# ScalarE normalises x and copies the values out in the second projections, PE adds the values' bias, and PE's wait for the output weights stands later

**Profiler page.** The page is one execution under the profiler, slowest core; times in us unless marked ns, Lnnn a source line. Parts: engine busy times, 40 slices in busy tenths (PEclk is TensorE's granted clock), DMA queues, the critical chain, the costliest instruction groups (busy, mean ns, idle before and its releaser), DMA issues. The chain is left out here.

```text
span 1229.5 us, 18943 instructions
## 1 busy us (share of the span) xinstructions
PE 930.4 (76%) x6570; PEld 439.1 (36%) x6570; DVE 597.6 (49%) x2007; ACT 791.4 (64%) x1186; POOL 360.0 (29%) x333
## 2 busy tenths in 40 slices
PE   4737964770799999999999999988599458577750
PEld 4624752330122222222222223323366346255650
DVE  7488667883002444434445162424342415385557
ACT  2133341552799999999999999874555535555640
POOL 6222442553200000000000000315774743553743
PEclk9767987885799999999999999999799769798775
DMA  3000006556911212121211121357864534465741
GB/s 96 1 1 1 1 1 147 140 148 182 333 53 52 69 52 69 51 68 51 65 40 61 51 69 52 89 137 226 173 141 153 178 99 148 140 193 128 153 127 51
DMA packets 90016, 122.58 MB, mean 100 GB/s; under 512 B 9486, under 2 KB 54287, under 8 KB 89810
## 3 DMA queue, kind: packets, MB, share of 16 engines
q1 hardware_dynamic: 76048, 92.92, 24.7%
q0 software_dynamic: 12448, 27.81, 10.4%
q10 hardware_dynamic: 1442, 0.86, 0.3%
HBM read 74.76 MB, written 46.79 MB: 99 GB/s over the span
## 5 line engine op out<-in xcount | busy, mean ns | idle before, releaser
L1472 ACT ACTIVATE s_e<-s_ps 128x1024 f32<-128x1024 f32 x512 | 487.0, 1025 | 30.7 <-PE s_ps L1621 29.7
L1634 PE MATMUL s_acc<-s_e,s_v 128*32 128x512 f32 x2048 | 274.1, 607 | 0.1
L1621 PE MATMUL s_ps<-s_q,s_k 64*128 64x512 bf16 x1024 | 196.0, 389 | 51.5 <-ACT s_e L1472 23.2
L1106 POOL DMA_INDIRECT x_in<-x_tokens,rows_of x72 | 71.8, 997 | 510.9 <-DVE rows_of L1265 455.6
L1621 PEld LDWEIGHTS s_ps<-s_q,s_k 64*128 64x128 bf16 x1024 | 49.2, 93 | 321.8 <-ACT s_e L1472 274.1
L2065 ACT ACTIVATE e_ht<-e_pn,ln_hid 128x288 f32<-128x288 f32 x192 | 86.1, 505 | 50.8 <-PE e_pn L1961 36.3
L1947 PE MATMUL e_ph<-w,e_xt 128*32 128x512 f32 x576 | 85.3, 639 | 36.6 <-ACT x_res L2032 16.6
L1977 PE MATMUL e_py<-w,e_ht 128*96 128x128 f32 x768 | 110.2, 294 | 2.3 <-issue 2.3
L1977 PEld LDWEIGHTS e_py<-w,e_ht 128*96 128x96 f32 x768 | 99.0, 180 | 3.3 <-issue 3.3
L1106 POOL DMA_INDIRECT e_ya<-y_rows,take x64 | 64.8, 1013 | 34.3 <-issue 29.9
L1961 PE MATMUL e_pn<-ident,e_hs 128*128 128x128 f32 x216 | 42.6, 316 | 41.9 <-DVE e_hs L2121 20.7
(11 more groups left out here) (423 smaller groups left out, 1440.2 us busy)
## 6 DMA issues: line engine op xcount, KB each, us to landing
s_k<-stack_k SPq DMA_DIRECT2D x32, 512.0 KB, 4.3
h_rows<-e_hs SPq DMA_DIRECT2D x54, 256.0 KB
s_q<-stack_q SPq DMA_DIRECT2D x32, 256.0 KB, 2.8
w<-in_w SPq DMA_DIRECT2D x1, 6144.0 KB, 22.0
h_rows<-x_res SPq DMA_DIRECT2D x18, 256.0 KB
y_rows<-e_ys SPq DMA_DIRECT2D x24, 192.0 KB
stack_q<-b_parts SPq DMA_DIRECT2D x8, 384.0 KB, 4.3
stack_k<-b_parts SPq DMA_DIRECT2D x6, 384.0 KB, 4.3
```

The lines of the kernel that those rows point to most:

```text
L1106: nc.gpsimd.indirect_dma_start(dst, None, rows, bass.IndirectOffsetOnAxis(ap=idx, axis=0), compute_op=op).then_inc(R["landed"][k % FLIGHT] ...
L1472: nc.scalar.activation(E[g % 4][:, 2 * pair:2 * pair + 2, :], pS[pair][:].rearrange("p (a s) -> p a s", a=2), ACT.Exp, scale=SCALE).then_i ...
L1621: last = nc.tensor.matmul(pS[pair][:, a * CH:(a + 1) * CH], K[c % 2][rows, pair, j * P:(j + 1) * P], Q[c % 2][rows, pair, :], start=True, ...
L1634: last = nc.tensor.matmul(acc[hu % 2][32 * h:32 * h + 32, :], V4[c % 2][:, j, h, :], E[g % 4][:, h, :], start=j == 0, stop=j == TB - 1)
```

**Old kernel.**

- time, median of 3: 1232.77 us (1232.11 to 1234.89)
- the profiled execution: 1231.2 us, span 1229.5 us
- busy over the span: PE 76%, ACT 64%, DVE 49%, POOL 29%
- second projections: from 189.8 to 304.3 us of the span
- DVE busy in 230 to 250 us: 18.18 of 20 us
- ACT busy in 230 to 250 us: 6.99 of 20 us
- PE busy in 230 to 250 us: 11.63 of 20 us
- matmuls of one chunk's values (L959, 8 records): 1.05 us at a high clock, 1.91 us at a low one
- first exponential of the scores: 314.15 us
- exponentials (L1472), x512: 487.0 us busy, idle before them 30.7 us

**Task.**

```python
x = x + _layernorm(_L0_attn_ref(_layernorm(x), ...))     # attention over channels
x = x + _layernorm(_L0_ffn_ref(_layernorm(x), ...))      # ternary feed-forward
x = x + _layernorm(_L1_attn_ref(_layernorm(x), ...))     # 16 heads, rotary
x = x + _layernorm(_L1_ffn_ref(_layernorm(x), ...))      # 24 experts, top 2

def _L1_attn_ref(x, Wq, bq, Wk, bk, Wv, bv, Wo, bo):
    def proj(W, b):
        y = jnp.einsum('bsd,ed->bse', x, W) + b
        return y.reshape(B, S, HEADS, HEAD_DIM).transpose(0, 2, 1, 3)
    q, k, v = proj(Wq, bq), proj(Wk, bk), proj(Wv, bv)
    q = _apply_rope(q, cos, sin) * scale
    k = _apply_rope(k, cos, sin)
    attn = jax.nn.softmax(jnp.einsum('bhsd,bhtd->bhst', q, k), axis=-1)
    out = jnp.einsum('bhst,bhtd->bhsd', attn, v)
    out = out.transpose(0, 2, 1, 3).reshape(B, S, HIDDEN)
    return jnp.einsum('bsd,ed->bse', out, Wo) + bo
```

**Change tried.** In the second projections DVE no longer writes the normalised x: it computes `-mean / deviation` for the batch (one operation of 128x8), and ACT writes `scale * x + bias` for the eight tiles. ACT also copies the values from PSUM to `v_all`, before its first operation of the step `w` = 1 of the chunk; DVE did it with the bias added. The bias is now a matmul of one row of ones by the row of biases ahead of each value matmul, into the same accumulation. In the scores PE's wait for the three output weights moves from before the first score to the end of the first half block.

```diff
--- before.py
+++ after.py
@@ -689,7 +689,7 @@
         ok = sb("b_ok", [HEADS, 2])
         pad = sb("b_pad", [32, 2 * L], BF16)
         st = sb("b_st", [P, T, 6])
-        mean, v128, r1, t1, t2 = (sb(f"b_s{i}", [P, T]) for i in range(5))
+        mean, v128, r1, t1, t2, nmr = (sb(f"b_s{i}", [P, T]) for i in range(6))
         pT = [pb("b_pt0"), pb("b_pt1")]
         pA = [pb("b_pa0"), pb("b_pa1")]
         pB = [pb("b_pb0"), pb("b_pb1")]
@@ -701,7 +701,7 @@
              "r_done", "mid_done", "lo_done", "sq_done", "n_mm", "n_read", "v_mm", "v_read", "m2_done", "sh_done",
              "m_done", "pad_done", "pad_out", "pad_in", "sh_out", "ok_done", "ok_mm"))
         part_out = [sem(f"b_part_out{i}") for i in range(4)]
-        vs = sem("b_vec")
+        vs, nmr_done = sem("b_vec"), sem("b_nmr_done")
         slot = lambda i: 2 * (i // 4 % 2) + i % 2
         part = lambda i, n: parts[:, slot(i), n, (i // 2 % 2) * CH:(i // 2 % 2 + 1) * CH]
         block = ctx.enter_context(nc.Block())
@@ -769,6 +769,18 @@
                 act.wait_ge(zt_mm, k + 1)
                 nc.scalar.copy(ZT[:, k * CH:(k + 1) * CH], pT[k % 2][:]).then_inc(zt_done, 1)
 
+            def normed(b):
+                act.wait_ge(nmr_done, b + 1)
+                for t in range(b * TB, (b + 1) * TB):
+                    z = nc.scalar.activation(Z[:, t, :], X[:, t, :], ACT.Identity, bias=nmr[:, t:t + 1],
+                                             scale=r1[:, t:t + 1])
+                z.then_inc(z_done, 1)
+
+            def value(k):
+                act.wait_ge(v_mm, k + 1)
+                nc.scalar.copy(R["V"][:, (k // 2) * NQ:(k // 2 + 1) * NQ, 4 * (k % 2):4 * (k % 2) + 4, :],
+                               pV[:].rearrange("p (t n e) -> p n t e", t=4, n=NQ)).then_inc(v_read, 1)
+
             def shift(b):
                 act.wait_ge(m2_done, b + 1)
                 nc.scalar.activation(m2[:], m2[:], ACT.Sqrt).then_inc(m_done, 1)
@@ -783,6 +795,7 @@
                 nc.scalar.copy(part(i, 1), r[:, i % 2, :]).then_inc(mid_done, 1)
 
             std(0)
+            normed(0)
             zt(0)
             for k in range(NCH):
                 if k % 2 == 0 and k // 2 + 1 < B:
@@ -791,6 +804,8 @@
                     zt(k + 1)
                 for w in range(2):
                     i = 2 * k + w
+                    if w == 1:
+                        value(k)
                     act.wait_ge(q_done, i + 1)
                     if i >= 8 and i % 4 < 2:
                         act.wait_ge(part_out[slot(i)], (i // 8) * 6 * 16)
@@ -804,6 +819,8 @@
                         norms(i - 2)
                     if i % 4 == 2 and i >= 6:
                         shift(i // 4 - 1)
+                    if i % 4 == 1 and i // 4 + 1 < B:
+                        normed(i // 4 + 1)
             mid(2 * NCH - 1)
             norms(2 * NCH - 2)
             norms(2 * NCH - 1)
@@ -846,11 +863,8 @@
                 tb = slice(b * TB, (b + 1) * TB)
                 v.wait_ge(std_done, b + 1)
                 c.run(nc.vector.reciprocal(r1[:, tb], r1[:, tb]))
-                for t in range(b * TB, (b + 1) * TB):
-                    z = nc.vector.tensor_scalar(Z[:, t, :], X[:, t, :], mean[:, t:t + 1], r1[:, t:t + 1],
-                                                ALU.subtract, ALU.mult)
-                    if t % TB == TB - 1:
-                        z.then_inc(z_done, 1)
+                nc.vector.scalar_tensor_tensor(nmr[:, tb], mean[:, tb], -1.0, r1[:, tb], ALU.mult,
+                                               ALU.mult).then_inc(nmr_done, 1)
 
             def rotate(i):
                 k, w = i // 2, i % 2
@@ -863,14 +877,6 @@
                 nc.vector.scalar_tensor_tensor(tb_[:, i % 2, :], pB[i % 2][:], bab[:, 2 * w + 1:2 * w + 2],
                                                cs[:, 1, t0:t0 + CH], ALU.add, ALU.mult).then_inc(ab_read, 1)
 
-            def value(k):
-                v.wait_ge(v_mm, k + 1)
-                nc.vector.tensor_tensor(
-                    R["V"][:, (k // 2) * NQ:(k // 2 + 1) * NQ, 4 * (k % 2):4 * (k % 2) + 4, :],
-                    pV[:].rearrange("p (t n e) -> p n t e", t=4, n=NQ),
-                    bv[:].rearrange("p (n e) -> p n e", n=NQ).unsqueeze(2).broadcast_to([P, NQ, 4, 32]),
-                    ALU.add).then_inc(v_read, 1)
-
             def remainder(i):
                 v.wait_ge(hi_done, i + 1)
                 if i >= 2:
@@ -897,15 +903,12 @@
             normed(0)
             v.wait_ge(w_in, 6 * 16)
             rotate(0)
-            value(0)
             for i in range(2 * NCH):
                 b = i // 4 + 1
                 if i % 4 == 0 and b < B:
                     stats(b)
                 if i + 1 < 2 * NCH:
                     rotate(i + 1)
-                    if i % 2 == 1:
-                        value((i + 1) // 2)
                 remainder(i)
                 if i % 4 == 1 and b < B:
                     normed(b)
@@ -956,8 +959,9 @@
                         if k >= 1:
                             pe.wait_ge(v_read, k)
                         for j in range(4):
+                            mm(pV[:, j * P:(j + 1) * P], R["ones"][0:1, :], bv[0:1, :], start=True, stop=False)
                             last = mm(pV[:, j * P:(j + 1) * P], ZT[:, (4 * k + j) * P:(4 * k + j + 1) * P], wv[:],
-                                      start=True, stop=True)
+                                      start=False, stop=True)
                         last.then_inc(v_mm, 1)
                     if w == 1 and k + 1 < NCH:
                         transposes(k + 1)
@@ -1700,8 +1704,9 @@
                             late_products(nc, pe, R, OT, k, i, pX[0])
                     if unrolled:
                         routes(k, g)
-
-            pe.wait_ge(w_in, 48)
+                    if first and g == G - 1:
+                        pe.wait_ge(w_in, 48)
+
             over_halves(pe, half)
             av(HB - 1, False, G - 2)
             av(HB - 1, False, G - 1)
```

**Outcome.** Change in run time: +1.6%.

| | before | after |
|---|---|---|
| time, median | 1232.48 us (1224.27 to 1239.54, 10 runs) | 1251.80 us (1245.72 to 1256.30, 10 runs) |
| ratio after to before | | 1.0156, 95% interval 1.0122 to 1.0190 |
| profiled execution, span | 1231.2 us, 1229.5 us | 1249.8 us, 1248.0 us |
| first statistics of the projections to first key load of the scores | 114.9 us | 136.4 us |
| first key load to first score matmul | 8.7 us | 5.1 us |

A forecast was written before the change was run, and what follows sets the result against it. The prediction took the sync queue's stack transfers to end the projections and ScalarE's exponentials to pace the scores. From 1232.8 us, minus 4.0 (scores' start) and minus 0.9 (projections) gave 1227.9 us, range 1222.5 to 1231.5.

The forecast's parts named there:

- PE's wait for the gate weights gave way to the wait for the first keys, minus 4.0 us: Start of the scores: PE could start near 309.4 instead of after the gate weights at 313.50, minus 4.0 us whole.
- Normalising on ScalarE lengthens the chain, plus 3.2 us: Projections: normalising on ScalarE, with extra operation and handoff, costs about 0.8 us, four times, plus 3.2 us.
- less overlap of VectorE with GpSimd gives back 1 us: Projections: VectorE overlaps less with GpSimd, minus 1 us.
- Six value copies leave VectorE's path, minus 3.6 us: Projections: six value copies ahead of the sync queue's tail leave VectorE's path, 0.6 us apart each, minus 3.6 us.
- The bias matmuls fall mostly beside VectorE's work, plus 0.5 us: Projections: the queue of bias matmuls on PE falls mostly beside VectorE's work, plus 0.5 us.
- the strongest way to the other side: Projections: doubled small matmuls with PE last in all six add 6 to 11 us, about 1237 us; chance of slower 0.06.
- The sync queue issues its transfers without a break to the end of the projections, so only the start of that tail counts.: End of projections: stack transfers issue nearly without a break from 270.18; only what brings that point forward counts.

**Why the prediction was wrong.**

The forecast was 1227.9 us in a range of 1222.5 to 1231.5 us; the change took 1251.8 us against 1232.5 us before, a ratio of 1.0156. "The projections" below are the stretch from their first statistics to the first key load of the scores; their length is read from one traced execution of each kernel. **The main cause is the bias matmuls of one row that alternate with value matmuls of 128 rows.** The same kernel with the same 32 bias matmuls laid over 128 rows took 1230.5 us (ratio 0.9993, interval 0.9962 to 1.0024), and its projections 112.9 us instead of 136.4 us. In the traces the 16 matmul records of a chunk of 512 rows (an f32 matmul shows as two) took 1.95 us in it and 3.4 us in the changed kernel, both at the high clock. With the bias matmuls taken out, and so the bias left out, the projections took 113.0 us. So without the alternation of row counts the excess of 23.5 us is gone. The additional matmuls as such cost nothing that the traces show; the times (0.9993 with them over 128 rows, 0.9958 with interval 0.9916 to 1.0000 without them) leave room for a few us. How the 23.5 us come about beyond the matmuls' own time is shown only in part (below).

Step by step:

- *PE's wait for the gate weights gave way to the wait for the first keys, minus 4.0 us.* Right in the trace: from the first key load to the first score 5.05 us pass instead of 8.74 us, minus 3.7 us, and the scores keep their length (509.7 against 510.1 us). With this part alone, the trace had minus 4.2 us; the times of that kernel were too scattered to show it (ratio 0.9997, interval 0.9960 to 1.0034).
- *Normalising on ScalarE lengthens the chain, plus 3.2 us, and less overlap of VectorE with GpSimd gives back 1 us.* Right in sign, too small: 2.2 us net against 5.5 us, by which it lengthened the projections with VectorE still copying the values; the 1 us wasn't measured by itself. The eight operations take 3.19 us as read from the other stage, but ScalarE also waits for the batch's scalars at that place in its order (10.7 us in all), and the casts behind it come late to VectorE, whose wait for them grew from 4.0 to 14.0 us. The forecast counted neither. With the copies on ScalarE too and no bias matmuls, the wait for scalars fell to 4.2 us and that for casts stayed at 13.9 us, while the projections came down to 113.0 us; so the first of the two fits the loss better, but neither is shown as its cause.
- *Six value copies leave VectorE's path, minus 3.6 us.* Right in sign, too small: without bias matmuls, the copy on ScalarE made the projections 7.4 us shorter than the copy on VectorE with the bias added. The two misses cancel: forecast plus 3.2, minus 1 and minus 3.6 is minus 1.4 us, and measured is minus 1.9 us (114.9 to 113.0). That this part of the sum came out is luck.
- *The bias matmuls fall mostly beside VectorE's work, plus 0.5 us.* **This step failed**, in the price and in the place. Even as the strongest way to the other side the forecast had priced them at 1.05 us more per chunk at the high clock. They took a chunk's values from 1.05 to 3.4 us, 2.3 us more, and PE was busy with the values for 35.3 us instead of 10.7 us. VectorE's slack could not hold that: its wait for PE's products went from 12.5 to 47.8 us. The price assumed that a small matmul costs what its neighbours of 128 rows had cost. Between matmuls of 128 rows the next load starts 0.11 us after the last one, beneath the running matmul; at a change between one row and 128 rows it starts 0.30 us after, at the same moment as the record of its own matmul. The 0.19 us more are about the length of a load (0.18 to 0.19 us).
- *The sync queue issues its transfers without a break to the end of the projections, so only the start of that tail counts.* This held only while its inputs came faster than it issues. From the first transfer of that tail to the first key load it was 34.6 us before (270.18 to 304.77) and 43.8 us after (281.82 to 325.59), because the queue ran dry twice, for 5.5 and 4.2 us.

What PE does more isn't by itself the loss. With the copy of values on VectorE, the one-row bias matmuls gave PE 19.8 us more to do and cost 5.9 us of projections (120.4 to 126.3); with the copy on ScalarE, 25.2 us more to do and 23.4 us (113.0 to 136.4). Two things go with the larger loss. One is the clock: for the same 242 matmul records of the projections PE was busy 92.2 us at a mean granted clock of 0.69 in the changed kernel, and 83.7 us at 0.74 with the copy on VectorE. The other is a ring that the timeline shows: PE can't write a chunk's values before ScalarE has copied the last chunk's, ScalarE comes to that copy only behind the next transpose, which PE makes behind its value matmuls, and sometimes behind a square root that waits for VectorE. Here it is in the trace of the changed kernel:

```profile
239.60 0.80 PE L963 MATMUL b_pv<-b_wv,b_zt 128*128 128x128 f32 x2
...
245.53 0.59 ACT L770 COPY b_zt<-b_pt 128x512 f32<-128x512 f32 x1 [3.09 <-PE b_pt L937]
...
247.13 1.02 PE L957 MATMUL b_pb<-b_zt,b_wab 128*128 128x512 f32 x2
...
249.21 0.74 DVE L895 TENSOR_SCALAR b_m<-b_n,b_kmax 16x1024 f32<-16x1024 f32 x1
...
249.98 1.06 ACT L786 ACTIVATE b_m<-b_m 16x1024 f32<-16x1024 f32 x1 [1.84 <-DVE b_m L895]
...
250.95 0.56 ACT L781 COPY v_all<-b_pv 128x512 f32<-128x512 f32 x1
...
251.56 0.48 PE L962 MATMUL b_pv<-b_bv,ones 1*128 1x128 f32 x2 [3.41 <-ACT v_all L781]
...
252.39 0.79 PE L962 MATMUL b_pv<-b_bv,ones 1*128 1x128 f32 x2
```

PE stands 3.4 us for a copy of 0.56 us whose input had been ready since 240.4, and 0.8 us after it resumes the granted clock falls from 1.00 to 0.50 (2.4 to 1.2 GHz) and its pairs take 0.79 us. The ring's share isn't settled. A wait for the copies alone isn't the loss: with the bias over 128 rows PE still waited 5.3 us for them, with no bias matmuls 3.8 us, and the projections were 113 us. With ScalarE's copy moved ahead of the transpose's, PE's waits of 8.9 us were gone and the projections took 123.4 us in the traced execution, which lasted 1232.5 us, but four other executions of that kernel lasted 1246.7 to 1248.3 us. Their granted clock over the span was 0.873 to 0.877 against 0.882 in the traced one; where they were long isn't known.

The Trainium skill, "TensorE: Matmul & The Clock Gate", section "LDWEIGHTS (loading the stationary operand)", says that a load costs by its columns and not by its rows. The trace agrees: the one-row loads took 184 ns in the median and the 128-row loads beside them 189 ns. The Trainium skill says on the same page, section "The mechanism", that a weight load is pulled ahead of running matmuls where its row group doesn't conflict or where it goes to a background weight buffer, and then, of what overlaps, that it does so only where the row groups differ. Here the measurement decides against that "only": loads for 128 rows overlapped with matmuls of the same 128 rows (0.111 us a record against loads of 0.19 us), and in the alternation with one-row matmuls the pitch rose to 0.208 us a record.

**What to carry to other kernels.**

A bias added by a matmul of one row isn't priced by its row, nor by the pitch of its neighbours: read the pitch of records in a place where the shapes alternate as they will, or give the bias matmul the rows of the matmuls around it. When work moves to an idle engine, look at what is queued behind it in that engine's order and at which buffer its completion frees, for an engine that is idle 36% of the span (ScalarE here) isn't thereby idle at that place. And a queue that ends a stage is a fixed tail only as long as its inputs arrive faster than it issues.

**What the runs showed of the hardware.**

- Alternating f32 matmuls of one row and of 128 rows start at a pitch of 0.208 us a record (0.415 us a pair) at the high clock and 0.36 us (0.72 us a pair) at the low one. With 128 rows in both it is 0.111 us and 0.21 us. Between the two kernels the matmuls differ only in the row count. The extra time stands at each change of the row count (0.30 us between loads there, 0.11 us within a pair). Whether another row count below 128 would do the same wasn't tried.
- PE did more in the projections and its granted clock didn't rise for it: over the projections it was 0.69 with the one-row bias matmuls and 0.75 before, in the whole span 0.877 and 0.883. With the bias over 128 rows it was 0.78 and 0.891. In the first value matmuls of the changed kernel PE was busy without a break from 202 to 211 us and stayed at 0.50; but in the kernel with ScalarE's copy moved ahead, with the same one-row matmuls, 202 to 205 us had 0.95, so the row count alone doesn't set it.
- Executions of the same kernel on one core scattered by up to 20 us (the kernel before: 1218.06 to 1238.24 us in 25 runs). The shortest had a granted clock of 0.889 and the longest 0.875. The stretch behind the scores, which none of the kernels touches, took 401.7 to 414.0 us in the eight traces. Differences of 3 to 4 us were seen in the traces and not in the times.
